# Weights of table-found tiles copied on VectorE by a register index, and a new order around the routed groups

### Which function is being tuned?

```
x = layernorm(x + attention(x))
scores = softmax(x @ gate_w.T)
idx = top_k(scores + gate_bias, 2);  gates = scores at idx
y = sum over e of gate_e * ((silu(x @ w1[e].T) * (x @ w3[e].T)) @ w2[e].T)
z = silu(x @ sw1.T) * (x @ sw3.T) @ sw2.T        # shared, 2 x 128 wide
out = layernorm(x + y + z)
```

### Which lines change?

The copy of all expert weights in DRAM and the loads from it go away. VectorE reads four expert numbers from the table into registers and copies each tile's weights (128x384 fp32) out of `we`. The ring of such weights has 4 places, not 6, and that of routed outputs 4, not 3. Shared chunk 1 stands between the groups of the two sequences. In attention, the router of chunks 1 and 2 comes a tile or so sooner, and the table of the first sequence later, behind the last norm; the scatters are spread otherwise over the tiles. Token loads of groups 0 and 1 no longer wait for the table. Gathers are counted per tile, an rstd no longer stands between the gathers of chunk 3, and the last two tiles are finished one by one.

```diff
-    WRING = 6
-    YRING = 3
+    WRING = 4
+    YRING = 4
...
-    STEPS = ([("s", 0, s) for s in range(SH)] + [("r", n, 0) for n in range(B * RG)]
-             + [("s", f, s) for f in (1, 2, 3) for s in range(SH)])
+    STEPS = ([("s", 0, s) for s in range(SH)] + [("r", n, 0) for n in range(RG)]
+             + [("s", 1, s) for s in range(SH)] + [("r", n, 0) for n in range(RG, B * RG)]
+             + [("s", f, s) for f in (2, 3) for s in range(SH)])
...
+    PARTS = [(0, CT), (CT, 2 * CT), (2 * CT, 3 * CT), (3 * CT, NT - 2), (NT - 2, NT - 1), (NT - 1, NT)]
...
# SyncE
-            def load_w(m):
...
-            sp.wait_ge(w_all_made, 48)
             for b in range(B):
-                sp.wait_ge(table_ready, b + 1)
-                ahead = MG if b == 0 else WRING - MG + 1
-                for k in range(ahead):
-                    load_w(MG * b + k)
                 sp.wait_ge(scattered[b], 16 * NT // B * TOPK)
                 for k in range(RG):
+                    if k == FG:
+                        sp.wait_ge(table_ready, b + 1)
                     load_x(RG * b + k)
-                    if k >= FG and ahead + k - FG < MG:
-                        load_w(MG * b + ahead + k - FG)
...
# GpSimd, after rstd1_tile(g)
-                if g == NT - 3:
-                    scatter(1, 0)
+                if g in (NT - 4, NT - 3):
+                    scatter(1, 2 * (g - NT + 4))
+                    scatter(1, 2 * (g - NT + 4) + 1)
                 if g == NT - 2:
-                    for t in range(1, CT):
-                        scatter(1, t)
-            for f in (2, 3):
-                for t in range(CT):
-                    scatter(f, t)
-            for f in (0, 1, 2):
+                    scatter(2, 0)
+            for t in range(1, CT):
+                scatter(2, t)
+            for t in range(CT):
+                scatter(3, t)
+            for f in (0, 1):
                 for t in range(CT):
                     gather(f, t)
-            rstd2_tiles(0, 0, CT)
-            rstd2_tiles(1, CT, 2 * CT)
-            for t in (0, 1):
-                gather(3, t)
-            rstd2_tiles(2, 2 * CT, 3 * CT)
-            for t in (2, 3):
-                gather(3, t)
-            rstd2_tiles(3, 3 * CT, 3 * CT + 2)
-            rstd2_tiles(4, 3 * CT + 2, NT)
+            rstd2_tiles(0)
+            for t in range(CT):
+                gather(2, t)
+            rstd2_tiles(1)
+            for t in range(CT):
+                gather(3, t)
+            for k in range(2, len(PARTS)):
+                rstd2_tiles(k)
...
# VectorE
+            def pick_w(m):
+
+                n = group_no(m)
+                b, k = divmod(m, MG)
+                if m == 0:
+                    dve.wait_ge(ld_we, 48)
+                if m >= WRING:
+                    dve.wait_ge(ffn_made, Z["r", group_no(m - WRING)] + 1)
+                dve.wait_ge(table_ready, b + 1)
+                _, experts = nc.values_load_multi_w_load_instructions(
+                    table[0:1, b, 1, CT * k:CT * k + tiles_of(n)], engines=[mybir.EngineType.DVE], min_val=0,
...
+                for t, e in enumerate(experts):
+                    last = nc.vector.tensor_copy(w_in[:, m % WRING, t, :],
+                                                 we[:, bass.ds(e, 1), :].rearrange("p e c -> p (e c)"))
+                last.then_inc(w_picked, 1)
...
# VectorE, the loop over attention tiles and what follows it
-                if g == 14:
-                    tile_table(0)
-                if g == 15:
-                    router_top(2)
+            router_slots(2)
             norm1_sum(NT - 1)
...
             norm1_apply(NT - 2)
-            router_slots(2)
+            h_step(0)
             norm1_apply(NT - 1)
...
+            tile_table(0)
+            h_step(1)
+            router_centre(3)
+            router_top(3)
+            shared_sum(0)
+            router_slots(3)
+            router_counts(1)
+            h_step(2)
+            pick_w(0)
+            h_step(3)
+            pick_w(1)
+            y_skip(0)
+            h_step(4)
+            pick_w(2)
+            h_step(5)
+            pick_w(3)
+            y_rows(0)
+            h_step(6)
+            y_rows(1)
+            h_step(7)
+            tile_table(1)
+            y_skip(1)
+            h_step(8)
+            pick_w(4)
+            h_step(9)
+            pick_w(5)
+            shared_sum(1)
+            h_step(10)
+            y_rows(2)
+            h_step(11)
+            pick_w(6)
+            y_rows(3)
+            h_step(12)
+            pick_w(7)
...
# TensorE, the loop over steps
                 if j == 2:
+                    transpose_x1(3)
                     logits(3)
-                    down(1)
                     transpose_x_in(0)
                     transpose_x_in(1)
...
-                if j == 2:
-                    up(j, lambda: ranks(3))
-                else:
-                    up(j)
...
+                up(j)
+                if j > 1 and not (kind == "r" and n == RG):
+                    down(j - 1)
                 if j == 2:
+                    ranks(3)
```

More of the change, by code:

```diff
@@ L61, in attention_moe_block @@
     M = {name: n for n, name in enumerate(M_USES)}
-    STEPS = ([("s", 0, s) for s in range(SH)] + [("r", n, 0) for n in range(B * RG)]
-             + [("s", f, s) for f in (1, 2, 3) for s in range(SH)])
+    STEPS = ([("s", 0, s) for s in range(SH)] + [("r", n, 0) for n in range(RG)]
+             + [("s", 1, s) for s in range(SH)] + [("r", n, 0) for n in range(RG, B * RG)]
+             + [("s", f, s) for f in (2, 3) for s in range(SH)])
     STEP_OF = {(kind, n, s): j for j, (kind, n, s) in enumerate(STEPS)}
-    Z_USES = [("s", 0)] + [("r", n) for n in range(B * RG)] + [("s", f) for f in (1, 2, 3)]
+    Z_USES = ([("s", 0)] + [("r", n) for n in range(RG)] + [("s", 1)] + [("r", n) for n in range(RG, B * RG)]
+              + [("s", 2), ("s", 3)])
     Z = {use: n for n, use in enumerate(Z_USES)}
+    PARTS = [(0, CT), (CT, 2 * CT), (2 * CT, 3 * CT), (3 * CT, NT - 2), (NT - 2, NT - 1), (NT - 1, NT)]
     def tiles_of(n):
@@ L84, in x_loads @@
         return sum(1 if more_no(k) is None else tiles_of(k) for k in range(n % RING, n + 1, RING))
-    def w_loads(m):
-        return sum(tiles_of(group_no(k)) for k in range(m % WRING, m + 1, WRING))
-    w_all = nc.dram_tensor("w_all_scratch", (E, P, 3 * P), f32, kind="Internal").ap()
     xs_dram = [nc.dram_tensor(f"xs_scratch{b}", (REGION, D), f32, kind="Internal").ap() for b in range(B)]
@@ L198, in attention_moe_block @@
         ld_ws = [sem(f"ld_ws{n}") for n in "132"]
-        w_all_made, ld_we = sem("w_all_made"), sem("ld_we")
+        ld_we = sem("ld_we")
         watt_ready = sem("watt_ready")
@@ L212, in attention_moe_block @@
         x_loaded = [sem(f"x_loaded{k}") for k in range(RING)]
-        w_loaded = [sem(f"w_loaded{k}") for k in range(WRING)]
+        w_picked = sem("w_picked")
         xsT_made, xsT_ready = sem("xsT_made"), sem("xsT_ready")
@@ L218, in attention_moe_block @@
         y_stored = [sem(f"y_stored{k}") for k in range(YRING)]
-        gathered = [[sem(f"gathered{f}{k}") for k in range(2)] for f in range(NCH)]
+        gathered = [[sem(f"gathered{f}{t}") for t in range(CT)] for f in range(NCH)]
         y2_ready = sem("y2_ready")
@@ L233, in _ @@
             for n in range(3):
-                sp.dma_start(w_all.rearrange("e p c -> p e c")[:, :, P * n:P * (n + 1)],
-                             (w1T_in, w3T_in, w2T_in)[n][:, SH * P:NE * P].rearrange("p (e c) -> p e c", c=P)
-                             ).then_inc(w_all_made, 16)
                 sp.dma_start(we[:, :, P * n:P * (n + 1)],
@@ L271, in load_x, with store @@
                     return
-                for t, r in enumerate(entries(n, 0, REGION - P)):
+                b, k = divmod(more_no(n), MG)
+                _, first_rows = nc.values_load_multi_w_load_instructions(
+                    table[0:1, b, 0, CT * k:CT * k + tiles_of(n)], engines=[mybir.EngineType.SP], min_val=0,
+                    max_val=REGION - P,
+                    skip_runtime_bounds_check_because="the table is made with min against this most")
+                for t, r in enumerate(first_rows):
                     sp.dma_start(x_in[:, n % RING, t, :], rows_in[bass.ds(r, P), :]).then_inc(x_loaded[n % RING], 16)
-            def store(f, part=0, parts=1):
-                sp.wait_ge(o_ready, f + part + 1)
-                t0, t1 = CT * f + CT // parts * part, CT * f + CT // parts * (part + 1)
+            def store(k):
+                sp.wait_ge(o_ready, k + 1)
+                t0, t1 = PARTS[k]
                 sp.dma_start(out.rearrange("b (t p) d -> p (b t) d", p=P)[:, t0:t1, :], o[:, t0:t1, :]
                              ).then_inc(stored, 16)
-            sp.wait_ge(w_all_made, 48)
             for b in range(B):
-                sp.wait_ge(table_ready, b + 1)
-                ahead = MG if b == 0 else WRING - MG + 1
```

(98 more changed lines are left out.)

### What does the profiler show before the change?

One profiled execution on the slowest core, in us unless ns is written; L12 is line 12 of the kernel. 1 busy time (PEld: TensorE's weight loads), 2 busy tenths in 40 slices (PEclk: granted clock), 3 DMA queues, 4 the chain that ended last, 5 costly groups with the idle time before them and its releaser, 6 DMA issues.

```text
span 174.7 us, 2790 instructions
## 1 busy us (share of the span) xinstructions
PE 128.6 (74%) x843; PEld 101.6 (58%) x843; DVE 96.4 (55%) x389; ACT 60.6 (35%) x122; POOL 81.5 (47%) x108
## 2 busy tenths in 40 slices
PE   7799998887999696928999981499999987600000
PEld 2466785765688395508999970399995635400000
DVE  4059573749868978824549570011319495399070
ACT  3354644621454464343445531135454220000000
POOL 3006141310388515787737700177773478825710
PEclk9999999999999999995699997569999999965555
DMA  4999999995011100888835899965646212150400
GB/s 125 275 346 335 331 422 423 421 419 213 6 36 48 39 6 30 246 286 292 255 113 157 232 324 278 276 210 150 186 108 162 60 49 62 30 150 5 115 30 30
DMA packets 30143, 31.79 MB, mean 182 GB/s; under 512 B 2736, under 2 KB 27184, under 8 KB 29104
## 3 DMA queue, kind: packets, MB, share of 16 engines
q1 hardware_dynamic: 21568, 24.12, 41.4%
q0 software_dynamic: 2048, 4.20, 8.1%
q10 hardware_dynamic: 6512, 3.29, 6.5%
HBM read 16.92 MB, written 16.25 MB: 190 GB/s over the span
## 4 chain that ended last, share of the span: by engine, by line
PE 53%; DVE 20%; POOL 7%; issue 7%; DMA 6%; ACT 2%; SPq 1%; POOLq 0%; ACTq 0%; DVEq 0%
PE ps_s L966 12%; PE ps_s L856 7%; PE ps_z L987 5%; PE ps_z L893 5%; PE ps_z L991 5%; PE ps_t L936 4%; DVE xs L712 4%; POOL xs_scratch L343 3%; DMA x_in<-xs_scratch 3%; DMA watt<-in_w_att_dram 3%; PE ps_m L827 3%; POOL y_back L354 2%; PE ps_s L959 2%; PE ps_m L907 2%; PE ps_t L871 2%
## 5 line engine op out<-in xcount | busy, mean ns | idle before, releaser
L354 POOL DMA_INDIRECT y_back<-ys_scratch,rows_y x32 | 30.6, 956 | 26.0 <-DMA ys_scratch<-y_out 17.1
L343 POOL DMA_INDIRECT xs_scratch<-x,slots x32 | 31.4, 983 | 11.6 <-issue 8.7
L697 DVE TENSOR_TENSOR h<-silu,ps_s 128x512 f32<-128x512 f32 (+1 forms) x20 | 13.2, 673 | 31.9 <-PE ps_s L966 23.6
L320 POOL TENSOR_TENSOR rstd<-ve,minus_half 128x1 f32<-128x1 f32 x16 | 9.3, 581 | 41.1 <-DVE ve L593 41.0
L893 PE MATMUL ps_z<-v,pT 128*128 128x128 f32 x144 | 19.3, 279 | 2.3 <-ACT pT L433 2.3
L893 PEld LDWEIGHTS ps_z<-v,pT 128*128 128x128 f32 x144 | 17.6, 192 | 5.5 <-ACT pT L433 3.4
L424 ACT ACTIVATE probs<-ps_s,negmax 128x128 f32<-128x128 f32 (+7 forms) x16 | 11.9, 741 | 23.8 <-DVE negmax L547 23.8
L856 PE MATMUL ps_s<-kT,qT 128*128 128x512 f32 (+3 forms) x48 | 18.4, 495 | 0.0
L460 ACT ACTIVATE silu<-ps_s 128x512 f32<-128x512 f32 (+1 forms) x20 | 11.8, 588 | 17.8 <-PE ps_s L959 14.5
L547 DVE TENSOR_REDUCE negmax<-ps_s 128x1 f32<-128x128 f32 (+7 forms) x16 | 12.1, 756 | 7.5 <-PE ps_s L858 7.4
L959 PE MATMUL ps_s<-x1T,ws 128*128 128x512 f32 x32 | 15.0, 599 | 0.3 <-DVE h L697 0.3
(11 more groups left out here) (130 smaller groups left out, 213.3 us busy)
## 6 DMA issues: line engine op xcount, KB each, us to landing
xs_scratch<-y_back SPq DMA_DIRECT2D x2, 4160.0 KB, 19.8
w_in<-w_all_scratch SPq DMA_DIRECT2D x30, 192.0 KB, 3.4
ys_scratch<-y_out ACTq DMA_DIRECT2D x10, 256.0 KB, 3.2
x_in<-xs_scratch SPq DMA_DIRECT2D x30, 64.0 KB, 2.5
x_in<-xs_scratch SPq DMA_DIRECT2D x4, 256.0 KB, 4.7
out_dram<-xs SPq DMA_DIRECT2D x3, 256.0 KB, 2.7
xT<-in_xT_dram SPq DMA_DIRECT2D x2, 256.0 KB, 4.8
xT<-in_xT_dram SPq DMA_DIRECT2D x1, 512.0 KB, 9.1
```

The costliest lines, as they stand in the source:

```text
L343: nc.gpsimd.indirect_dma_start(xs_dram[f // 2], bass.IndirectOffsetOnAxis(slots[:, f, k, t:t + 1], 0), x1[:, CT * f + t, :], None).then_in ...
L354: nc.gpsimd.indirect_dma_start(y_back[:, f, t, k, :], None, ys_dram[f // 2], bass.IndirectOffsetOnAxis(rows_y[:, f, k, t:t + 1], 0)).then_ ...
L697: nc.vector.tensor_tensor(h[:, j % 4, 0:w], silu[:, j % 2, 0:w], ps_s[:, j % 2, C:C + w], ALU.mult).then_inc(h_ready, 1)
```

### How fast was the old version?

| what | value |
|---|---|
| median of 3 runs | 177.9 us (177.08 to 180.22) |
| profiled execution | 176.76 us, span 174.7 us |
| TensorE busy | 128.6 us (74% of the span) |
| VectorE busy | 96.4 us (55%) |
| GpSimd busy | 81.5 us (47%) |
| ScalarE busy | 60.6 us (35%) |
| DMA | 31.79 MB, mean 182 GB/s |
| chain that ended last | TensorE 53%, VectorE 20%, GpSimd 7%, issue 7%, DMA 6% |
| weight loads of table-found tiles | 30 of 192 KB, median 3.4 us to landing |

### What was expected?

Bound by one chain passing between engines, not one busy engine. From a gather at 131, two gather runs (10 us each), an rstd and 9.5 us give span 162, 12 to 13 less than 174.7; predicted 165.5 us, range 160.5 to 171.5.

### Did it help?

Faster: a run takes 4.5% less time than it did.

The kernel takes 169.35 us (168.43 to 170.48, 3 runs) against 177.9 before; the ratio is 0.9545, with a 95% interval of 0.9398 to 0.9692. The profiled execution took 168.43 us with a span of 166.7 us, 8.0 less than before.

What follows compares the result with a forecast made beforehand.

Steps and rivals of the forecast that it cites:

- three places of gain: End of attention, first norm about 5 us sooner; gap between routed halves, 6 us gained; tail, about 6 us.
- The first norm should end about 5 us sooner, and the scatters of both halves with it: End of attention: last rstd's 3.8 us wait behind six scatters and 3 us tile table move behind it; about 5 us sooner.
- The token load no longer queues behind the table, and one shared chunk fills the gap: Between routed halves: 4.96 us token wait, TensorE idle 103.6 to 111.6; chunk about 4 us; first gather at 131, 6 us gained.
- A pick costs about 3 us: VectorE, eight picks: 0.9 us register read plus four copies of 0.5 us each, charged at 3 us against the gains.
- The new order issues all eight in a row, and the last part is one tile: about 6 us: Tail: GpSimd's 4.29 us wait before the rstd splitting the last gathers, and 1.09 us in it, go; about 6 us.
- The rival: VectorE register reads stall several us per pick, eight cost 20 us or more, about 182 us; chance of slower 0.03.

### Why the prediction came near, and which steps of it failed

The forecast was 165.5 us, from a span of 162; the kernel took 169.35, in the range, with a span of 166.7. The direction was right, and so were two of the three places of gain, the gap between the halves (a half is the six groups of one sequence) and the tail; the sizes were not, and for the gap the prediction named the wrong cause. Of the missing 4.7 us of span, 3.0 came before the first gather of the second half (expected at 131, measured 133.98) and 1.7 behind it (31 expected, 32.7 measured).

**Main causes of the gain.** There are two. First, the weight loads are gone. Before, SyncE issued twelve of them from 95.87 on, and the second half's first tokens only at 106.64; after, these go out at 102.09. With nothing changed but the weights copied on VectorE, the kernel before fell from 177.38 to 172.75 us (ratio 0.9712, 0.965 to 0.9774). There these tokens went out at 103.06, 3.6 us sooner, and took 2.7 us from issue to landing where they had taken 5.0; so the weights had held them by their issue on SyncE and by their DMA traffic. TensorE's last shared product then ended 3.1 us sooner (148.84 against 151.94) and the span 3.0. With the weights loaded again in the changed kernel, ahead of the tokens of the table-found tiles, SyncE was busy with them for 11 us, TensorE waited 7.05 and 7.62 us for these tokens, and the kernel took 188.45 us; that run brings back the traffic too, so the issue alone has no price.

Second, the wait in the tail. GpSimd stood 4.29 us before an rstd that split the last gathers, because VectorE, which waited for TensorE's last shared products, came late to the sums. With that order of the tail the span ended 22.7 to 23.0 us behind the last shared product, in the kernel before and in three variants. With the gathers in a row it ended 35.9 to 36.1 us behind the last routed product, in the changed kernel and in three variants, while the last shared product lay 20.0 to 25.7 us ahead of the end; so the shared chunks no longer decide it. With the old order of the tail and the shared chunk behind both halves again, the changed kernel took 173.62 us (0.979, 0.9719 to 0.986). With only the chunk between the halves it took 170.83 (0.9556, 0.9511 to 0.9601), and with only the gathers in a row 168.96 (0.9424, 0.9354 to 0.9494). So either cures the wait, the order of the gathers more, and no run shows that the chunk adds anything to it. About 3% for the first cause (0.9712) and about 2% for the second (from there to 0.9545) make up the whole.

**"The first norm should end about 5 us sooner, and the scatters of both halves with it" failed.** It ended 1.6 us sooner. The variance that the last rstd needs was finished at 73.05 before and 73.06 after: taking out the 3 us of the tile table was paid back by the router of chunk 2, which now stands ahead of the sum of tile 14, on which TensorE's last attention step waits. And GpSimd still issued two scatters, from 73.14 to 75.51, ahead of that rstd. Then the table, put behind the norm on VectorE, held up the router of chunk 3. In ScalarE's program the copy of the first routed tokens stands behind the router's exponent, and a load of its function table (1.28 us) stands between the two. ScalarE's timeline after the change and, under it, TensorE's:

```profile
80.07 0.23 ACT L428 ACTIVATE expo<-cent 128x32 f32<-128x32 f32 x1 [0.75 <-DVE cent L584]
80.32 1.28 ACT L508 ACT_TABLE_LOAD   x1
81.61 0.20 ACT L508 ACTIVATE act_dummy<-warm 128x1 f32<-128x1 bf16 x1
81.72 1.05 ACT L435 COPY xsT<-ps_t 128x512 f32<-128x512 f32 x2
```

```profile
78.78 1.07 PE L958 MATMUL ps_t<-ident,x_in 128*128 128x128 f32 x8
82.39 3.10 PE L988 MATMUL ps_s<-xsT,we 128*128 128x128 f32 x16 [2.54 <-issue]
```

TensorE stood 2.54 us until that copy was there. The second half's scatters of chunk 3 began at 89.52, against 90.71, and the first products of the first half's last group at 100.93, against 101.22. The changed kernel without the new tail and the early shared chunk, at 0.979, is not faster than the kernel before with only the weights copied on VectorE, at 0.9712, so no gain of the new router order shows. Both have the old tail, though, and their last shared products end together, at 148.74 and 148.84; what the router order is worth with the new tail stays open.

**"The token load no longer queues behind the table, and one shared chunk fills the gap" named the wrong cause.** Before, the table was ready at 94.80 and the token load went out at 106.64: what it had queued behind was weight loads. The change itself moves the table to 105.92. With the second half's token loads put back behind it they went out at 108.34, and the way from attention's last rstd to the first gather took 2.6 us more; the ratio of 0.9541 does not show this, and the changed kernel's interval of 0.9398 to 0.9692 is too wide to. Nor was the chunk needed in the gap: with it moved back, the second half's first group started at 108.36 instead of 111.77, but the second group waited for tokens behind the table and started at 113.80 against 113.99. The chunk, put at about 4 us, took TensorE 5.8 (1.88, 1.88 and 2.05). And TensorE did not stand from 103.6 on: it ran six more products from 104.38 to 105.3. The gain here was 3.4 us, not 6.

**"A pick costs about 3 us": mis-sized, as a term of the sum.** A pick is VectorE's read of one group's expert numbers with the copies of their weights. A read of the table took 0.75 to 1.20 us, four copies 1.17 to 1.37 us, together about 2 to 2.5. The charge of 3 us on the path was near what the kernel before lost when only the weights were copied on VectorE: its first half ended 3.3 us later, though not by one pick but by several shorter waits. In the changed kernel TensorE waited 0.23 us for picked weights.

**"The new order issues all eight in a row, and the last part is one tile: about 6 us" gave 4.6.** The two runs of gathers and the rstd between took 21.0 us (133.98 to 154.98), as the prediction took them. Behind the last gather came 11.7 us, not 9.5: the rstd of chunk 2 now waits behind that gather, VectorE norms chunk 2 only from 156.09 on and sums the last two tiles after it, and each of these has an rstd of its own, at 158.66 and 160.55. Before, 10.1 us stood there. What the new order is worth depends on the shared chunk. From the first gather of the second half to the end, with the chunk between the halves, the old order took 34.2 us and the new one 32.7; with the chunk last, 39.2 and 32.7. So the new order reaches the 32.7 without the chunk.

The rival, register reads that stall VectorE until the picks cost 20 us on the path, did not come: none of the eight reads in the changed kernel took over 1.20 us.

### What carries over to other kernels?

Read an engine's queue for what stands ahead of the transfer that ends a wait: twelve loads that nothing needed yet held the tokens that everything waited for, and it paid to move them to an engine at half load (VectorE, 55% busy), though that engine then delayed the half before. Look across runs for the instruction that the span follows at a fixed distance: what comes sooner without moving it, as the first gather did in the old tail, gains no time. When two parts of a change cure the same wait, undoing either alone shows little, so undo both before calling them neutral. Work taken off a chain gains nothing if other work is put onto it ahead of the same wait.

### What did the runs show of the hardware?

VectorE's copies from SBUF to SBUF were cheaper than its product from PSUM suggested: 128x384 fp32 took 372 ns on average, and four in a row 1.17 to 1.37 us, or 0.29 to 0.34 us each, where three quarters of the 0.69 us of a 128x512 product are 0.52. By the Trainium skill, "VectorE: DVE Perf Modes", section "What auto-detection actually checks", a copy of one source whose source and destination are both in SBUF can run in a doubled mode if their outer dimensions are even or equal. By that page's 0.96 GHz and one element per cycle, 384 elements would take 0.4 us, an estimate; the four copies in 1.17 us, 0.29 each, agree with the faster mode.

TensorE's granted clock was 0.50 from 110 to 115 us before, which is 1.2 GHz, and TensorE had stood from 105.3 to 111.6; in the same five microseconds after the change it was 1.00, or 2.4 GHz. Sixteen products of the first group of the second half took 3.52 us before and 1.95 after, so the idle gap cost more than its own length.
